# Edge sums by target, a fourth mask slot, one exponent for the second attention layer, and edge terms as bf16 parts

**Profile.** One profiled execution on the slowest core, in us unless ns is written; L12 is line 12 of the kernel. 1 busy time (PEld: TensorE's weight loads), 2 busy tenths in 40 slices (PEclk: granted clock), 3 DMA queues, 4 the chain that ended last, 5 costly groups with the idle time before them and its releaser, 6 DMA issues. The chain is left out here.

```text
span 2501.4 us, 63883 instructions
## 1 busy us (share of the span) xinstructions
PE 1876.9 (75%) x24587; PEld 1492.8 (60%) x24702; DVE 1497.5 (60%) x2352; ACT 1100.2 (44%) x1774; POOL 851.1 (34%) x613
## 2 busy tenths in 40 slices
PE   4799999539999634767777771288816999999996
PEld 2698999426666434667667671277814555555554
DVE  6898999165666535888888885399971110110113
ACT  1455555105554316888888881198910110110100
POOL 0999897035554505656655600000031000000000
PEclk8899999669999867999999996599968999999998
DMA  1100000121111111123213112301020000000001
GB/s 48 37 14 13 13 14 13 28 62 39 41 42 41 32 61 37 35 36 35 34 30 30 15 31 60 106 16 27 10 80 14 9 7 6 6 8 4 13 15 41
DMA packets 134984, 75.13 MB, mean 30 GB/s; under 512 B 65226, under 2 KB 122863, under 8 KB 134512
## 3 DMA queue, kind: packets, MB, share of 16 engines
q1 hardware_dynamic: 131415, 69.13, 12.0%
q0 software_dynamic: 3328, 2.56, 0.6%
HBM read 53.01 MB, written 18.66 MB: 29 GB/s over the span
## 5 line engine op out<-in xcount | busy, mean ns | idle before, releaser
L1946 ACT ACTIVATE branch_mask<-branch_row,att_att 128x3126 bf16<-128x3126 f32 (+1 forms) x208 | 467.5, 2293 | 82.8 <-PE branch_acc L2020 48.0
L2020 PE MATMUL branch_acc<-branch_v,branch_mask 128*128 128x102 bf16 x5000 | 274.2, 213 | 122.5 <-DVE branch_mask L1978 61.7
L427 POOL DMA_INDIRECT swp_slab<-records,e_rows x100 | 331.7, 3317 | 90.3 <-POOLq L108 55.6
L1978 DVE TENSOR_TENSOR branch_mask<-branch_mask,k_C 128x3126 bf16<-128x3126 bf16 (+1 forms) x208 | 303.8, 1491 | 68.8 <-ACT branch_mask L1946 68.3
L2020 PEld LDWEIGHTS branch_acc<-branch_v,branch_mask 128*128 128x128 bf16 x5000 | 243.7, 100 | 139.0 <-DVE branch_mask L1978 73.3
L2278 DVE SCALAR_TENSOR_TENSOR sage_y<-sage_pO,k_rdeg,sage_b 128x128 f32<-128x128 f32 x125 | 34.6, 344 | 470.7 <-PE sage_pO L2203 470.4
L859 PE MATMUL sage_pA<-k_C,k_x_parts 128*128 x2175 | 304.9, 297 | 4.7 <-issue 0.8
L859 PEld LDWEIGHTS sage_pA<-k_C,k_x_parts 128*128 x2250 | 173.1, 98 | 132.1 <-issue 1.6
L2259 ACT ACTIVATE sage_aggT<-sage_pA 128x640 f32<-128x640 f32 x25 | 17.6, 703 | 496.0 <-PE sage_pO L2203 392.6
L351 PE MATMUL swp_pw<-swp_key_hot,swp_low_hot 128*128 128x100 bf16 x1568 | 199.5, 216 | 30.1 <-DVE swp_key_hot L345 30.1
L859 PE MATMUL sage_pA<-k_C,sage_parts 128*128 x1460 | 203.4, 297 | 2.2
(11 more groups left out here) (297 smaller groups left out, 3190.6 us busy)
## 6 DMA issues: line engine op xcount, KB each, us to landing
branch_row<-dst_row SPq DMA_DIRECT2D x24, 384.0 KB
mean_feat<-in_edge_attr SPq DMA_DIRECT2D x100, 72.0 KB, 1.9
branch_row<-dst_row SPq DMA_DIRECT2D x8, 411.0 KB, 6.4
sum_shares<-dst_rows SPq DMA_DIRECT2D x10, 320.0 KB, 5.6
sage_edges<-edgeT SPq DMA_DIRECT2D x25, 122.5 KB
table<-lin_tab SPq DMA_DIRECT2D x5, 340.0 KB, 2.5
branch_tab<-table SPq DMA_DIRECT2D x8, 212.5 KB
att_sums<-branch_sums SPq DMA_DIRECT2D x8, 212.5 KB
```

What stands on the lines that cost most here:

```text
L427: pool.indirect_dma_start(slab[:, t % 2, j * ROW:(j + 1) * ROW, :].rearrange("p e f -> p (e f)"), None, k.records, bass.IndirectOffsetOnAx ...
L1946: nc.scalar.activation(mask[:, slot(e, s), cols(lo, hi)], row[:, cols(lo, hi)], ACT.Relu, bias=g.att[:, 1, bass.ds(h + s * heads, 1)], sca ...
L1978: dve.tensor_tensor(at[:, cols(lo, hi)], at[:, cols(lo, hi)], k.C[:, s, cols(lo, hi)], ALU.min).then_inc(masked, 1)
L2020: ins = pe.matmul(block_of(e, t), mask[:, slot(e, s), t * P:(t + 1) * P], v[:, s, 0:2, :, :].rearrange("p x r c -> p (x r c)"), start=Fals ...
```

**Timings so far.**

- three runs: 2512.57, 2518.39 and 2521.12 us; median 2518.39
- profiled execution: 2503.54 us; span of the profile 2501.4 us
- busy PE, DVE, ACT, POOL: 1876.9, 1497.5, 1100.2, 851.1 us
- granted TensorE clock: 0.900 in the mean

**Computes.**

```python
def gat_conv(x, src, dst, W, att_src, att_dst, bias, heads, out_c, concat):
    xh = (x @ W).reshape(N, heads, out_c)
    a_src = jnp.sum(xh * att_src, axis=-1)
    a_dst = jnp.sum(xh * att_dst, axis=-1)
    alpha = jax.nn.leaky_relu(a_src[src] + a_dst[dst], 0.2)
    m = jax.ops.segment_max(alpha, dst, num_segments=N)
    e = jnp.exp(alpha - m[dst])
    s = jax.ops.segment_sum(e, dst, num_segments=N)
    msg = xh[src] * (e / s[dst])[:, :, None]
    out = jax.ops.segment_sum(msg, dst, num_segments=N)
    ...
def _sage_conv(x, edge_attr, src, dst, W, b, ew, eb):
    edge_emb = edge_attr @ ew.T + eb
    agg = jax.ops.segment_sum(x[src] + edge_emb, dst, num_segments=n) + x + eb
    deg = jax.ops.segment_sum(jnp.ones(...), dst, num_segments=n) + 1.0
    return (agg / deg[:, None]) @ W + b
```

**Change tried.** It is made of these parts; names as in the diff.

1. `mean_layer`: the one-hots become the weights and the 49 parts move; targets lie on partitions. `finish_sums` adds the three parts and keeps the sums in SBUF (`k.esum`); nothing is stored for them.
2. `rest_of_sums`: adds into `k.esum`, takes `k.rdeg` from it, splits the sums and the edge weights of the five layers into bf16 parts, turns these by PE and stores them to DRAM (`edgeT`, `ewT`, `ewT2`).
3. Tables and sums of attention lie head by head in DRAM.
4. `branch_sums`: four mask slots of 3126 columns in place of three of 3200; a head's sums go into the slot of a 26th unit, and ACT waits for their store at tile 3; five parts of `v` of five tiles; the last tile's mask matmul has 54 weight columns.
5. The second layer sums by the new `scaled_sums`: near and far source factors, one exponent per pair, one DVE pass, the same matmuls. The two blocks that it used before become blocks for the wide case.
6. `sage_layers`: edge terms by bf16 weights of 102 and 51 rows, two edge buffers, no weights to turn; `aggregate_strip` takes only the 565 live columns in the last strip.

```diff
-MASKS = 3
+MASKS = 4
-V_PARTS = ((0, 7), (7, 13), (13, 19), (19, 25))
+V_PARTS = tuple((lo, lo + PERIOD) for lo in range(0, TILES, PERIOD))
...
# aggregate_strip
+    live = min(SW, N_NODES - i * SW)
-                for lo, hi in halves(SW):
+                for lo, hi in halves(live):
...
# mean_layer
-                    dve.tensor_scalar(sums[:, :], pE[:, :], loops[:, :], None, ALU.add).then_inc(sums_out, 1)
+                    dve.tensor_scalar(k.esum[:, t, 0:1], pE[:, 0:1], 1.0, None, ALU.add)
+                    dve.tensor_reduce(k.esum[:, t, 1:E1], pE[:, 1:ER].rearrange("p (j f) -> p f j", j=3), AX_X,
+                                      ALU.add).then_inc(sums_out, 1)
...
-                        ins = pe.matmul(pE[:, :], eparts[:, n % 2, c, :], hot[:, n % 2, c // EG, :, c % EG],
+                        ins = pe.matmul(pE[:, :], hot[:, n % 2, c // EG, :, c % EG], eparts[:, n % 2, c, :],
...
# rest_of_sums
-                for t in range(TILES):
-                    ins = pe.matmul(pD[:, t:t + 1], row[0:1, t * P:(t + 1) * P], one[:, :], start=True, stop=True)
+                for i, (lo, hi) in enumerate(groups):
+                    for t in range(lo, hi):
+                        ins = pe.transpose(pS[:, i, (t - lo) * P:(t - lo + 1) * P],
+                                           estack[:, t].rearrange("p w j f -> p (w j f)"), identb[:, :])
...
+                for i, (lo, hi) in enumerate(groups):
+                    sp.wait_ge(e_out, i + 1)
+                    sp.dma_start(k.edgeT[:, lo * P:hi * P], eT[:, lo * P:hi * P]).then_inc(stored, 16)
+                sp.wait_ge(w_out, 2)
+                sp.dma_start(k.ewT, wT[:, :, :]).then_inc(stored, 16)
+                sp.dma_start(k.ewT2, wT2[:, :, :]).then_inc(stored, 16)
...
# branch_sums
-        mask = m.sb("mask", [P, MASKS, NP], BF16)
+        mask = m.sb("mask", [P, MASKS, LIVE], BF16)
...
+        UNITS = TILES + 1
         def slot(e, s):
-            return (e * TILES + s) % MASKS
+            return (e * UNITS + s) % MASKS
...
-                            act.wait_ge(tiles_done, freed(e, h, s))
+                            if s == MASKS - 1:
+                                act.wait_ge(stored, h * 16 + 16)
+                            else:
+                                act.wait_ge(tiles_done, freed(h, s))
...
                         dve.wait_ge(tiles_done, h * TILES + 2 * TILES)
-                        dve.wait_ge(stored, h * 16 + 16)
...
# sage_layers
-                            if i == 0:
-                                pe.wait_ge(ew_slot, l + 1)
-                            pe.wait_ge(edges_in, (l * STRIPS + i) * 16 + 16)
-                            for lo, hi in halves(SW):
-                                pe.matmul(pA[:, i % 2, lo:hi], ewT[:, par, :], edges[:, lo:hi],
+                            at = edges[:, edge_slot(par, i), :]
+                            pe.wait_ge(ew_in, 32)
+                            pe.wait_ge(edges_in[edge_slot(par, i)], edge_count(l, par, i))
+                            for of, rows in ((ewT, ES), (ewT2, ES // 2)):
+                                weights = of[:, bass.ds(l, 1), :].rearrange("p a d -> p (a d)")
+                                for lo, hi in halves(SW):
+                                    pe.matmul(pA[:, i % 2, lo:hi], weights, at[0:rows, lo:hi],
...
# attention_sums
-            store_rows(nc, k, g, [(1, g.dst_row)], f"drow{n}", False)
+            store_rows(nc, k, g, [(1, g.dst_row)], f"drow{n}", None)
             branch_sums(nc, k, g)
-        always = None if n == 2 else True
-        store_rows(nc, k, g, [(2, g.dst_rows[0]), (3, g.dst_rows[1])], f"drows{n}", always)
-        gat_sums(nc, k, g, always)
+        else:
+            store_rows(nc, k, g, [(1, g.scale_row)], f"srow{n}", None)
+            scaled_sums(nc, k, g)
+        store_rows(nc, k, g, [(2, g.dst_rows[0]), (3, g.dst_rows[1])], f"drows{n}", True)
+        gat_sums(nc, k, g, True)
```

More of the change, by code:

```diff
@@ L61 @@
 ER = 3 * FE + 1
+E1 = FE + 1
+ES = 2 * 3 * E1
 E_SLAB = 24 * EC * P
@@ L1198, in rest_of_sums @@
         hot = m.sb("hot", [P, EB, P], BF16)
[L1199 to L1204 removed]
+        more = m.sb("more", [P, E1], F32)
+        ew = m.sb("ew", [P, LAYERS, E1], F32)
+        erest, wrest = m.sb("erest", [P, TILES, E1], F32), m.sb("wrest", [P, LAYERS, E1], F32)
+        estack = m.sb("estack", [P, TILES, 2, 3, E1], BF16)
+        wstack = m.sb("wstack", [P, LAYERS, 3, 3, E1], BF16)
+        identb = m.sb("identb", [P, P], BF16)
+        eT = m.sb("eT", [ES, NP], BF16)
+        wT, wT2 = m.sb("wT", [ES, LAYERS, D], BF16), m.sb("wT2", [ES // 2, LAYERS, D], BF16)
+        pE = m.ps("pE", [P, ER])
+        pS = m.ps("pS", [ES, 4, 2 * BANK], BF16)
+        pW, pW2 = m.ps("pW", [ES, 2 * BANK], BF16), m.ps("pW2", [ES // 2, 2 * BANK], BF16)
+        made, moved, loaded, keyed, part, hots, chunks, got, summed = (
+            m.sem(n) for n in ("made", "moved", "loaded", "keyed", "part", "hots", "chunks", "got", "summed"))
+        ew_in, e_parts, w_parts, e_turned, w_turned, e_out, w_out, stored = (
+            m.sem(n) for n in ("ew_in", "e_parts", "w_parts", "e_turned", "w_turned", "e_out", "w_out", "stored"))
         STEPS = 5
+        PER_BANK = 2 * BANK // P
+        groups = [(lo, min(TILES, lo + PER_BANK)) for lo in range(0, TILES, PER_BANK)]
         def loops(eng, name, before, body):
@@ L1222, in _ @@
             def _(sp):
-                sp.sem_inc(stored, 16)
+                sp.sem_inc(summed, 1)
+                with nc.allow_non_contiguous_dma(reason="rows of 64 bytes"):
+                    sp.dma_start(ew[:, :, 0], a["ebs"].rearrange("l d -> d l")).then_inc(ew_in, 16)
+                    sp.dma_start(ew[:, :, 1:E1], a["ews"].rearrange("l d f -> d l f")).then_inc(ew_in, 16)
                 def before(p):
@@ L1879, in load_tab, with store, next_head @@
                     def load_tab(h):
-                        sp.dma_start(tab[:, :, :], g.table[:, :, bass.ds(h * w1, w1)]).then_inc(tab_in, 16)
-                    def store(h):
+                        sp.dma_start(tab[:, :, :], g.table[bass.ds(h, 1)].rearrange("a p t c -> p (a t) c")
+                                     ).then_inc(tab_in, 16)
+                    def store(e, h):
                         sp.wait_ge(added, h + 1)
-                        sp.dma_start(g.sums[:, :, bass.ds(h * w1, w1)], sums[:, :, 0, :]).then_inc(stored, 16)
-                    sp.sem_inc(stored, 16)
-                    load_tab(0)
-                    for x in range(len(CHUNKS)):
-                        load_row(0, x)
-                    with sp.Fori(1, heads) as h:
+                        sp.dma_start(g.sums[bass.ds(h, 1)].rearrange("a p t c -> p (a t) c"), room(e, 1)
+                                     ).then_inc(stored, 16)
+                    def next_head(e, h):
                         sp.wait_ge(v_ready, h * len(V_PARTS))
@@ L1898, in _ @@
                             load_row(h, x)
-                        store(h - 1)
-                    store(heads - 1)
+                        store(1 - e, h - 1)
+                    sp.sem_inc(stored, 16)
+                    load_tab(0)
+                    for x in range(len(CHUNKS)):
+                        load_row(0, x)
+                    next_head(1, 1)
+                    with sp.Fori(1, heads // 2) as u:
+                        for e in (0, 1):
+                            next_head(e, u * 2 + e)
+                    store(1, heads - 1)
                     sp.wait_ge(stored, 16 * heads + 16)
@@ L2016, in head @@
                                           start=s == 0 and t % PER_BANK == 0, stop=False, skip_group_check=True)
+                            if s == 0:
+                                pe.matmul(block_of(e, LAST)[:, 0:half], k.zeros[:, 0:P],
+                                          v[:, 0, 0, :, :].rearrange("p r c -> p (r c)"), start=False, stop=False,
+                                          skip_group_check=True)
                             for x, (lo, hi) in enumerate(pieces(s)):
@@ L2019, in head @@
                                 for t in range(lo, hi):
-                                    ins = pe.matmul(block_of(e, t), mask[:, slot(e, s), t * P:(t + 1) * P],
+                                    wide = cols(t, t + 1)
+                                    ins = pe.matmul(block_of(e, t)[0:wide.stop - wide.start], mask[:, slot(e, s), wide],
                                                     v[:, s, 0:2, :, :].rearrange("p x r c -> p (x r c)"),
```

346 lines of the change are left out of this document (229 added, 117 removed).

**Forecast.** It took waits among engines to bound branch_sums heads, DVE the second layer's sum stage, PE the closing layers; −38.4 − 3 − 2 − 1 − 54.5 − 35.8 − 10 + 0.5 = −144.2 gave 2374 us on the median's footing, range 2345 to 2410.

**Effect.** Run time went down by 6.0%.

| | before | changed |
|---|---|---|
| median of four runs | 2517.66 us | 2365.42 us (2363.43 to 2373.39) |
| ratio | | 0.9403, 95% interval 0.9375 to 0.943 |
| profiled execution, span | 2503.54, 2501.4 us | 2366.84, 2364.9 us |

2374 was forecast; the time lies 9 us under it and inside the range. The two spans differ by 136.5 us, the medians by 152.2: the profiled execution of before was a quick one, that of the changed kernel was not.

A forecast was written before the change was run, and what follows sets the result against it.

The forecast's parts named there:

- Heads: branch_sums: a fourth mask slot brings a five-tile period from 12.63 us to a floor of 11.4; −38.4 us over eight heads.
- the store wait is covered by 4.0 us of room: branch_sums: ACT's fourth tile starts 4.0 us after the sums are ready, a store takes at most 3.2; no cost.
- DVE's part of a period: branch_sums: DVE needs 3.47 + 4 × 1.79 = 10.6 us at most per period, under ACT's 11.3.
- heads gain little: Rival, branch_sums: DVE passes a tenth longer beside busy POOL keep engines waiting; −10 for −38.4, 2402 us; chance 0.20.
- the slower rival: branch_sums: masks at 6252-byte steps lose their packed rate; +208 to +264 us, about 2647 in all; chance 0.03.
- Tables: Attention tables and sums by head: store excess −4, gat_nodes +1, together −3 us; start of branch_sums another −2.
- Sum stage: Second attention layer: one DVE pass for two makes PE the bound, −54.4; start −7.3, skips +6.9, short passes +0.3; −54.5 us.
- Closing layers: Closing layers: start −6, bf16 edge terms −18.2, narrower last strip −11.6; together −35.8 us.
- Mean layer: mean_layer: edge-sum matmuls move 49 columns for 128; between 0 and −27 by PE's share of ACT's waits, taken −10 us.
- rest_of_sums: rest_of_sums: one-column matmuls and their row wait go, a chain of some 15.6 us comes; +0.5 us (−3 to +4).
- The footing: Whole kernel: 2359.3 us on the profiled execution's footing, 14.9 below the median of three runs; 2374 on the median's.

The follow-up runs named there:

- idle_pool: The changed kernel, but POOL computes only one column in 17 of the factors v, the rest holding a constant; 2357.05 us.
- three_slots: The changed kernel, but in branch_sums ACT and DVE wait for the tile three back, as with three mask slots; 2414.35 us, 0.9587 of before.
- late_direct: The changed kernel, but the first tile that DVE makes alone in a head is tile 3 and not tile 2; 2366.82 us.

**Why the prediction held, step by step.**

- **Heads.** The mechanism was right: floor 11.4 forecast, 11.22 measured; 32 × 1.47 = −47 inside heads, and +0.69 × 7 = +5 across, where I had put nothing. The +0.69 goes with DVE's eight short mask passes that lie between: they take 0.72 us in place of 0.58, and in `idle_pool`, where they take 0.56, the interval is 17.44. `three_slots` puts the gain on the slot. Wrong was the sentence that the store wait is covered by 4.0 us of room: I measured that room to where ACT's tile stood before. ACT now comes to it at 1026.74 − 2.27 = 1024.47, 0.2 us after the sums are ready (1024.26), so the room went with the gain, and the landing is waited for. It costs 2.0 us net (`late_direct`), because DVE is nearly as full as ACT.
- **DVE's part of a period.** I took 10.6 "at most" from two quick rows; the means of before were 3.55 and 1.89 us, 11.1 in all, and now it is 3.6 + 4 × 1.93 = 11.3. It decided little here, but it is why the heads can't get shorter by ACT alone. The rival "heads gain little" fell, though its condition, passes longer beside POOL, came; so did the slower rival: in the last head, once POOL has nothing left to do, 17 masked passes take 1.77 to 1.79 us, at all four slots.
- **Tables.** Forecast −3 with gat_nodes +1 and stores −4; measured −0.1 and −3.4 (14.4 us behind the last head's store to 11.0). The missing term was gat_linear, +5.0: I priced the loads of short runs and forgot the stores of them, and what is queued behind those. At the start of branch_sums PE does begin 2.6 us earlier after the block's start (forecast 2), but the first direct pass only 0.4: PE's start was not what that stretch waited for.
- **Sum stage.** −56.0 against −54.8. PE's 1250 passes took 142.1 us, 143 forecast; PE began 6.75 us in, 6.3 forecast. (The ten loads of 0.111 us are 1.11 a step and not 1.12, which makes 1 us.) Wrong was that at most half of DVE's time is left: one pass takes 0.88 us, 109.7 in all and not 94, and DVE is busy 111.0 of 141 us and not half idle. PE's 1.12 was still the longer. The skips cost 6.6 (1715.48 to 1725.32 is 9.84, less 3.23), 6.9 forecast; taken out, 7.0.
- **Closing layers.** −32.8 against −35.8. Start 1.73 us in place of 6.94: −5.2 for −6. Edge terms −0.62 a strip for −0.73: 0.74 in place of 0.54, the cost of going from 102 to 51 weight rows and from 51 to 128, which I had put at nothing. The last strip is 2.31 us shorter, as forecast (the 0.054 there is a fifth of 0.27; as it is put it can't be followed).
- **Mean layer.** The mis-sized term: −10 forecast, −16.8 measured, of which the swap alone is 14.3. I had split PE's saving by two waits of ACT, and these did not tell who sets the cadence: PE did in two thirds of the batches, until the saving left it waiting for others.
- **rest_of_sums.** +0.8 against +0.5. Its last store, of 51 rows, is issued at 883.47 and the next block begins at 888.63, 5.2 us, against the 3.2 that I took as the most. The Trainium skill's rule on the engines of a transfer (DMA: Bandwidth & Descriptors, "Why a DMA increments its semaphore by 16 and not by 1") had put 1 us on it; the trace agrees in sign, with 1.9. Five stores stand ahead of this one on the queue, so no run shows how much of it is the number of rows.
- **The footing.** 2359.3 was forecast for an execution like the profiled one, and 2366.84 came: 7.5 too low, of which 6.0 lie in blocks that nobody touched. On the median 14.9 were added, and it came out 9 lower. The misses in the touched stretches range from −6.8 (mean_layer) to +5.0 (gat_linear) and leave 1.5 in sum: that the whole came so near is luck in part, and the table by stretch is the better test.

**What to carry to other kernels.**

When a wait is removed, measure the room of every other wait on that engine from where the engine will then stand, not from where it stood. A layout that helps the reader is paid by the writer: price the runs on both sides, and what is queued behind them. Where two engines are filled alike, adding to one costs in full (here ACT, 19.5 us for 18.4) and relieving one alone gives little (2.0 and 4.4), so try one run in each direction before believing in a bound.
